# A macaron block (MoE, attention, MoE) on one core: fillers, residuals, v and the first weight splits moved at the stage borders, shared tiles two experts later

## The diff under test

Six things change. The shared tiles stand behind experts 15, 20, 25 and 29 instead of 13, 18, 23 and 28. The final results of a layer have eight rooms instead of six, so no load waits for a room. Before attention ScalarE and GpSimd split the first k and q weights ahead of the roots and copies of the rows, and ScalarE's roots of tiles 2 and 3 come behind the copies of tiles 0 and 1. TensorE issues the residuals and the v products between the four transpositions, with 14 fillers ahead of the first. The first projection uses bank 6 instead of bank 0. In the routings there are 10 new fillers behind the logits, in the second layer 10 more ahead of its transpositions, 18 instead of 12 behind the ranks, and 13 instead of 20 ahead of the experts.

```diff
-FIRST = (13, 18, 23, 28)
+FIRST = (15, 20, 25, 29)
-XG, YB, ZB = 4, 4, 6
+XG, YB, ZB = 4, 4, 8
...
-                   oT_all[:, :], probs_all[:, 0:TOP_K * D]]
+                   oT_all[:, :], probs_all[:, 0:TOP_K * D], v_all[:, :], xn_sb[:, 0:TOP_K, :].rearrange("p k d -> p (k d)")]
...
-        proj_bank = [bank[a] for a in (0, 3, 2, 1, 0)] + [bank[0]] * (len(order) - 5)
+        proj_bank = [bank[a] for a in (6, 3, 2, 1, 0)] + [bank[0]] * (len(order) - 5)
...
             for i in range(last):
-                if i >= ZB:
-                    sp.wait_ge(x_done, l * TT + i - ZB + 1)
-                sp.dma_start(z_sb[i % ZB], rows_of(l, i)).then_inc(z_in[l][i % ZB], 16)
+                sp.dma_start(z_sb[i], rows_of(l, i)).then_inc(z_in[l][i], 16)
...
             moe_pool(pool, 0)
-            split_rows(pool, 0)
-            split_rows(pool, 1)
+            for i in range(SB):
+                add_scaled(pool, 0, i)
             for key in splits(-1):
                 split_lo(pool, key)
-            split_rows(pool, 2)
-            split_rows(pool, 3)
+            for i in range(SB):
+                split_rows(pool, i)
...
+        def first_norms_act(act_e):
+
+            def turned(i):
+                transposed(act_e, 1, i, xT_ps[(TT + i) % 2][:, 0:D])
+
+            nc.scalar.activation(table_warm[:, 1:2], ones_e[:, 1:2], ACT.Sqrt)
+            for i in range(SB):
+                scale_results(act_e, 0, i)
+            for key in splits(-1):
+                split_hi(act_e, key)
+            root(act_e, 1, 0)
+            root(act_e, 1, 1)
+            for i in range(SB):
+                turned(i)
+                if i + 2 < SB:
+                    root(act_e, 1, i + 2)
...
+        def turn(pe, s, i):
+
+            n = s * TT + i
+            if n >= 2:
+                pe.wait_ge(xnT_copied, n - 1)
+            transpose_tile(pe, s, i, xT_ps[n % 2])
...
         def moe_pe(pe, l):
-            transpose_rows(pe, 2 * l, lambda i: logits(pe, l, i), l * SB)
+            first = l * SB
+            if l == 1:
+                keep_busy(10, bank[0])
+            for i in range(first, TT):
+                turn(pe, 2 * l, i)
+                if i > first:
+                    logits(pe, l, i - 1)
+            logits(pe, l, TT - 1)
+            keep_busy(10, bank[0])
...
             ins.then_inc(rank_mm, 1)
-            keep_busy(12)
+            keep_busy(18)
...
-            keep_busy(20)
+            keep_busy(13)
...
-            def beside(i):
-
-                if i == 2:
-                    residual(0)
-                if i == 3:
-                    residual(1)
-                    for p in projections(-1, None):
-                        project(p)
-
-            transpose_rows(pe, 1, beside, 0, SB)
+            def values(t):
+
+                pe.wait_ge(xnT_copied, TT + t + 1)
+                pe.wait_ge(kv_in, 32)
+                return project_values(("v", 0), t)
+
+            pe.wait_ge(y_copied, SLOT_TILES)
+            pe.wait_ge(z_in[0][1], 16)
+            keep_busy(14)
+            turn(pe, 1, 0)
+            turn(pe, 1, 1)
+            residual(0)
+            values(0)
+            turn(pe, 1, 2)
+            values(1)
+            turn(pe, 1, 3)
+            values(2)
+            residual(1)
+            values(3).then_inc(proj_mm, 1)
+            for p in projections(-1, None)[1:]:
+                project(p)
```

More of the change, by code:

```diff
@@ L525, in moe_pool, with add_scaled @@
             further_quads(pool, quads, alone, done)
-            for i in range(TT if l else SB):
-                pool.wait_ge(z_scaled, l * SB + i + 1)
-                nc.gpsimd.tensor_tensor(x_sb[:, i, :], x_sb[:, i, :], z_sb[i % ZB][:, TOP_K - 1, :], ALU.add).then_inc(x_part, 1)
+        def add_scaled(pool, l, i):
+            pool.wait_ge(z_scaled, l * SB + i + 1)
+            nc.gpsimd.tensor_tensor(x_sb[:, i, :], x_sb[:, i, :], z_sb[i][:, TOP_K - 1, :], ALU.add).then_inc(x_part, 1)
         def split_rows(pool, i):
@@ L582, in _ @@
             moe_pool(pool, 1)
+            for i in range(TT):
+                add_scaled(pool, 1, i)
         def split_hi(act_e, key):
@@ L620, in scale_results @@
         def scale_results(act_e, l, i):
-            act_e.wait_ge(z_in[l][i % ZB], 16 * (i // ZB + 1))
-            z = z_sb[i % ZB][:, TOP_K - 1, :]
+            act_e.wait_ge(z_in[l][i], 16)
+            z = z_sb[i][:, TOP_K - 1, :]
             nc.scalar.activation(z, z, ACT.Copy, scale=wgt[:, i, TOP_K - 1:TOP_K]).then_inc(z_scaled, 1)
@@ L642, in transposed, with norm_act @@
             ins.then_inc(xnT_copied, 1)
[L644 to L650, removed]
+        def first_norms_act(act_e):
[12 more added lines that the diff above has]
+                    root(act_e, 1, i + 2)
+        def norm_act(act_e, s, first=0):
             lag = 2 if s >= 1 else 1
[L652 to L655, removed]
+            for i in range(first, TT):
                 root(act_e, s, i)
                 if i - lag >= first:
[L658 to L662, removed]
+                    transposed(act_e, s, i - lag, xT_ps[(s * TT + i - lag) % 2][:, 0:D])
+            for i in range(TT - lag, TT):
                 transposed(act_e, s, i, xT_ps[(s * TT + i) % 2][:, 0:D])
@@ L705, in _ @@
             moe_act(act_e, 0)
-            norm_act(act_e, 1, 0, SB)
+            first_norms_act(act_e)
             copy_projected(act_e, ("v", 0))
@@ L972, in combine @@
                 dve.wait_ge(x_part, l * SB + i + 1)
-            return nc.vector.scalar_tensor_tensor(x_sb[:, i, :], z_sb[i % ZB][:, k, :], wgt[:, i, k:k + 1], x_sb[:, i, :],
+            return nc.vector.scalar_tensor_tensor(x_sb[:, i, :], z_sb[i][:, k, :], wgt[:, i, k:k + 1], x_sb[:, i, :],
                                                   ALU.mult, ALU.add)
@@ L1072, in _, with keep_busy @@
                             ins.then_inc(x_done, 1)
-        def keep_busy(count):
+        def keep_busy(count, unread=bank[7]):
             for _ in range(count):
-                nc.tensor.matmul(bank[7][:, 0:P], idle_ones[:], idle_ones[:], start=True, stop=True)
+                nc.tensor.matmul(unread[:, 0:P], idle_ones[:], idle_ones[:], start=True, stop=True)
         def transpose_tile(pe, s, i, xT):
@@ L1232, in attention_pe, with project_values @@
         def attention_pe(pe):
+            def project_values(p, t):
+                i = (p[1] // HKV) * SB + t
+                for k in range(KD):
+                    ins = nc.tensor.matmul(proj_bank[order.index(p)][:, t * DH:(t + 1) * DH], xnT[:, k, i * P:(i + 1) * P], wv_sb[:, k, :],
+                                           start=(k == 0), stop=(k == KD - 1))
+                return ins
             def project(p):
@@ L1237, in project @@
                 at = order.index(p)
-                if at == 4:
-                    pe.wait_ge(kv_copied, copied.index(("v", 0)) + 1)
-                elif at >= 5 and order[at - 1] in copied:
+                if at >= 5 and order[at - 1] in copied:
                     pe.wait_ge(kv_copied, copied.index(order[at - 1]) + 1)
@@ L1253, in project @@
                     for t in range(SB):
[L1254 to L1257, removed]
+                        ins = project_values(p, t)
                 else:
```

## The computation

```python
x = x + 0.5 * ffn(layernorm(x))       # 32 experts, top 4
x = x + attn(layernorm(x))            # 2 x 512 tokens, 16 heads, 4 kv heads, head size 128
x = x + 0.5 * ffn(layernorm(x))

# ffn
logits = x2d @ gate_w.T
rw, scores = softmax(logits), sigmoid(logits)
sel = top_k(scores, 4);  w = rw[sel] / rw[sel].sum()
# expert e: silu(x Wg[e]) * (x Wu[e]) Wd[e], 96 wide; and with 0.05 the chunk e // 2 of cWg, cWu, cWd, 128 wide

# attn: q, k, v = x wq, x wk, x wv; rope on q and k; scores decayed by head; out = o wo
```

## Where the time went without the edit

| | before |
|---|---|
| time, median of 3 | 603.84 us (602.82 to 605.83) |
| profiled execution | 598.9 us, span 597.2 us |
| TensorE (PE) busy | 516.6 us, 87% |
| VectorE (DVE) busy | 327.4 us, 55% |
| ScalarE (ACT) busy | 151.1 us, 25% |
| GpSimd (POOL) busy | 281.4 us, 47% |
| TensorE's granted clock, whole span | 0.926 |
| DMA | 97.24 MB, mean 163 GB/s |
| the chain that ended last | PE 59%, DVE 23%, DMA 6%, issue 6% |

### Its profile

How to read it: one execution, slowest core, us unless ns; L and a number is a source line. 1 busy time by engine, 2 the same in 40 slices (tenths; PEclk the granted TensorE clock), 3 DMA queues, 4 the chain that set the end, 5 groups by cost and what they waited for, 6 DMA issues and landing times.

```text
span 597.2 us, 10065 instructions
## 1 busy us (share of the span) xinstructions
PE 516.6 (87%) x3276; PEld 444.4 (74%) x3276; DVE 327.4 (55%) x1006; ACT 151.1 (25%) x413; POOL 281.4 (47%) x312
## 2 busy tenths in 40 slices
PE   8599999999068999999999999999668999999910
PEld 7488877787046888888888889888668887777710
DVE  6834433333256887865565857666574333333317
ACT  4102222222232223323223332322220222222211
POOL 0035666663245555555454545454103566666332
PEclk9679999999668999999999999999866999999965
DMA  7989996781632342223232323222394424678255
GB/s 225 325 250 331 325 330 221 269 282 58 219 138 72 97 128 67 90 71 88 55 89 69 87 76 96 80 77 57 101 364 169 142 90 152 217 277 272 72 208 175
DMA packets 54719, 97.24 MB, mean 163 GB/s; under 512 B 7424, under 2 KB 33280, under 8 KB 54656
## 3 DMA queue, kind: packets, MB, share of 16 engines
q1 hardware_dynamic: 45440, 75.49, 39.2%
q0 software_dynamic: 6912, 18.88, 9.5%
q10 hardware_dynamic: 2304, 2.10, 1.0%
HBM read 83.86 MB, written 12.58 MB: 161 GB/s over the span
## 4 chain that ended last, share of the span: by engine, by line
PE 59%; DVE 23%; DMA 6%; issue 6%; SPq 2%; POOL 1%; ACT 1%; DVEq 0%; POOLq 0%; ACTq 0%
PE bank L1177 8%; PE bank L1265 8%; PE bank L1172 8%; PE bank L1300 5%; PE bank L1196 4%; PE bank L1277 4%; PE bank L1198 4%; DVE shared L989 3%; DVE shared L990 3%; DVE shared L988 3%; PE bank L1144 3%; PE bank L1256 3%; DVE x_sb L973 3%; PE bank L1078 2%; PE bank L1297 2%
## 5 line engine op out<-in xcount | busy, mean ns | idle before, releaser
L490 POOL DMA_INDIRECT decay_all<-xn_dram,ids x72 | 69.8, 970 | 124.7 <-PE bank L1144 50.6
L929 DVE COPY oT_all<-bank 128x256 f32<-128x256 f32 x72 | 30.6, 425 | 136.1 <-PE bank L1144 113.8
L499 POOL DMA_INDIRECT z_dram<-probs_all,dest x72 | 70.3, 976 | 37.8 <-ACT probs_all L682 20.3
L561 POOL TENSOR_TENSOR shared<-shared 128x512 f32<-128x512 f32 x40 | 51.1, 1276 | 64.7 <-DVE shared L990 64.7
L1265 PE MATMUL bank<-split_sb 128*128 128x512 f32 x240 | 64.8, 406 | 1.2 <-DVE shared L990 0.6
L1177 PE MATMUL bank<-w_ch_sb,oT_all 128*128 128x256 f32 x256 | 65.7, 379 | 0.0
L674 ACT ACTIVATE rot<-bank 128x224 f32<-128x224 f32 x72 | 25.7, 357 | 149.7 <-PE bank L1177 144.7
L1172 PE MATMUL bank<-w_exp_sb,oT_all 128*128 128x192 f32 x256 | 55.1, 338 | 3.9 <-issue 1.8
L1172 PEld LDWEIGHTS bank<-w_exp_sb,oT_all 128*128 128x128 f32 x256 | 42.4, 189 | 17.1 <-DVE oT_all L929 9.9
L1313 PE MATMUL bank<-split_sb 128*128 128x256 f32 x384 | 53.4, 288 | 1.7 <-DVE split_sb L1008 1.7
L1277 PE MATMUL bank<-shared 128*128 128x256 f32 (+1 forms) x256 | 53.5, 332 | 1.6 <-POOL shared L561 1.6
(11 more groups left out here) (138 smaller groups left out, 942.2 us busy)
## 6 DMA issues: line engine op xcount, KB each, us to landing
shared<-w_up_piece SPq DMA_DIRECT2D x32, 448.0 KB
w_exp_sb<-w_exp SPq DMA_DIRECT2D x32, 384.0 KB, 9.4
shared<-w_down_piece SPq DMA_DIRECT2D x32, 256.0 KB
decay_all<-decay SPq DMA_DIRECT2D x32, 256.0 KB, 2.8
w_ch_sb<-w_ch SPq DMA_DIRECT2D x16, 384.0 KB, 9.9
shared<-z_dram SPq DMA_DIRECT2D x10, 512.0 KB, 5.5
wq_all<-wq SPq DMA_DIRECT2D x32, 128.0 KB, 2.0
wo_all<-wo SPq DMA_DIRECT2D x32, 128.0 KB, 2.0
```

Of the source, the lines that this page charges most:

```text
L490: pool.indirect_dma_start(out=xg[s], out_offset=None, in_=xn_dram[l][:, :], in_offset=bass.IndirectOffsetOnAxis(ap=ids[:, SEQ[t]:SEQ[t] + ...
L499: pool.indirect_dma_start(out=z_dram[l][:, :], out_offset=bass.IndirectOffsetOnAxis(ap=dest[:, SEQ[t]:SEQ[t] + 1], axis=0), in_=y_sb[s], i ...
L561: nc.gpsimd.tensor_tensor(dst, rope_a[r % 2], rope_b[r % 2], ALU.add).then_inc(roped, 1)
L929: nc.vector.tensor_copy(xgT[s], xT_ps[s][:, 0:D].rearrange("p (k t) -> p k t", k=KD)).then_inc(xgT_ready[s], 1)
```

## On the chip

Faster: a run takes 0.63% less time than it did.

The changed kernel is a little faster: 600.77 us against 603.9 us, ratio 0.9937 (95% interval 0.9914 to 0.996), or 3.1 us by the medians and 3.8 by the means. The ratio is that of the means and leaves out one slow execution of the changed kernel, 606.17 us. Timed twice more beside its variants it gave 0.996 (0.9933 to 0.9986) and 0.9923 (0.9894 to 0.9953).

The account below looks back on a forecast made before the run. TensorE was taken to bound the kernel nearly everywhere, busy 516.6 of 597.2 us. Gains of 4.6 + 1.1 + 1.6 + 0.5 = 7.8 us gave 596.2 us, between 592.5 and 600.2, with chance 0.87 of faster.

Parts of the forecast that it names:

- 7/20 of 6.95, that is 2.4 us, go, of which 2.3 lie on the path: Ahead of the experts: 13 fillers instead of 20 start them earlier, 4.6 us over both layers if the clock is up.
- The reverse case: Routings: new fillers delay both rank sums, shortened ones let experts start at 1.2 GHz; some 8 us, 605 us, slower 0.04.
- Border: Start of attention: residual and v work moves between the transpositions, 2.6 us, less about 1 us for later ones: 1.6 us.
- The wait for the first shared pieces: First shared tile: placed two experts later, its 1.1 us wait goes and the earlier start is kept; 1.1 us gained.
- The eight rooms: End of the layer: the eight rooms give nothing, since VectorE bounds the end.
- Clock kept up through the routings: Both routings: fillers that keep the clock up should give some 0.5 us.

## Review

### Why the prediction was wrong

The direction was right; the size, 7.6 us against a measured 3.1, was not. **The main cause:** a filler was priced at the mean of its block. A filler is an idle matmul of a tile of ones, recorded as two matmuls, and ahead of each expert stage 20 fillers became 13. That was to give 2.4 us a layer and gave 1.3 and 1.4, because the 14 matmuls that went ran at 2.4 GHz and those that stayed mostly at 1.2. Then, in the second layer, the 10 new fillers behind the logits ran at 1.2 GHz and held the rank sum back by 1.1 to 2.4 us after its input was ready, so that the stretch up to the rank sum is 1.2 us longer than before although its transpositions are faster. The profiles of all kernels with the old fillers (5), with the changed ones (9), and with the changed ones but none behind the second logits (4) show it, in means with their range:

| stretch | old | changed | changed, without fillers behind the second logits |
|---|---|---|---|
| start to first expert transposition | 38.9 us (38.3 to 39.4) | 37.5 us (36.4 to 38.7) | in the mean at the left |
| end of attention to second rank sum | 10.8 us (10.4 to 10.9) | 12.0 us (11.5 to 12.5) | 10.2 us (9.5 to 11.4) |
| members ready to second rank sum | 0.06 us (0.06) | 1.8 us (1.1 to 2.4) | 0.06 us (0.05 to 0.06) |
| last id product to second expert transposition | 6.2 us (5.7 to 7.0) | 4.8 us (4.4 to 5.1) | in the mean at the left |
| end of attention to second expert transposition | 30.6 us (30.3 to 31.6) | 30.0 us (29.4 to 30.8) | 28.5 us (27.9 to 29.9) |

Point by point:

- *"7/20 of 6.95, that is 2.4 us, go, of which 2.3 lie on the path", in both layers, 4.6 us.* This step failed by its size. A block of fillers is not worth its mean: this one begins at 1.2 GHz, and the last ones, which were removed, run at 2.4 (granted clock in the trace of before: 0.50 until 37 us, 1.00 from 38 to 39 us, where the block ends at 39.5). 40 filler matmuls took 6.95 us and 26 took 5.55, so 1.4 us went instead of 2.4. In the means of all profiles the first experts start 1.5 us earlier, of which 0.4 come from the routing ahead of the filler, and the second ones 0.6 us earlier after attention: 2.1 us.
- *The reverse case: fillers behind the logits at the low clock delay both rank sums.* I named it and gave it 4%, at 8 us together with late experts. Its first half came true in the second layer and, in a third of the profiles, a little in the first. In the first layer of the changed kernel the clock was up and 20 filler matmuls took 2.48 us, over before the members were ready; but in 5 of the 15 profiles with these fillers they took 4.4 to 4.6 us there and delayed the rank sum by 0.6 to 0.8 us. In the second layer 20 took 4.61 us at 1.2 GHz: members ready at 436.41 us, rank sum at 438.75. All nine profiles with these fillers show such a delay, 1.8 us in the mean, and none of the six without them does (0.06 us). The kernel that left them out and had 30 instead of 14 fillers at the border was 3.0 us faster than the changed one (598.34 against 601.38 us); the timing of either mending alone, both 0.9922 of before, can't be told from the changed kernel's 0.9937. The other new block in the second layer, 10 fillers ahead of the transpositions, seems to help: without the block behind the logits that stretch is 10.2 us in the mean where it was 10.8, but one of the four profiles has 11.4, and no run takes this block out alone. What I left out was this middle case, in which the fillers neither fail nor work but take back a part; it belonged into the likeliest sum.
- *Border: 2.6 us of residual and v move up, 1 us comes back by the later roots, 1.6 us gained.* This step failed too. The border alone measured 1.001 of before (0.9982 to 1.0038), which leaves no room for 1.6 us. From the scaling of the second room, a buffer of loaded results, to the k projection it takes 15.7 us with the change (7 profiles, 15.0 to 16.3) and 15.9 without (7 profiles, 14.9 to 16.8). The work moved up as forecast, 2.0 us instead of 4.8 from the start of the last transposition to the k projection, but that transposition came 2.0 us later in the trace. The clock fell to 1.2 GHz inside the first residual, which now stands ahead of the third transposition and took 1.80 us. With 30 instead of 14 fillers ahead, so that no idle time is left before the first transposition, the clock stays up, the residual takes 1.02 us and the stretch is 14.3 us (6 profiles): the gain I had forecast, but not in the kernel as it was changed. Counted from the last expert product instead, the same profiles show 0.7 us less than before. I had priced the moved work at the clock it needed and not at the one it would get.
- *The wait for the first shared pieces, 1.1 us, goes with the later place.* Right as a mechanism, but its 1.1 us were not there to be had: the later place alone does nothing (1.0016, and 0.9988 at the best). With the earlier start but the old place two of three kernels waited 3.5 and 3.6 us and then ran the shared tile at 1.2 GHz, a first expert stage of 117.4 and 116.3 us against 112.3 in the mean before; the third waited 0.6 us. With the new place and the earlier start none of 12 profiles had the wait. So the place is what keeps the earlier start: 2.9 us in the one pair timed side by side, though the changed kernel with the old place measured 0.9944, level with the changed kernel itself. As a term of its own I should have counted it at no more than half, for of four profiles with the old start and place only two had the wait.
- *The eight rooms (buffers for the results, before six) give nothing.* Right: 0.9955 without them and 0.996 with them.
- *Clock kept up through the routings, 0.5 us.* In the first layer it was (the rank sum's 8 matmuls took 0.66 us instead of 1.17), and from the rank sum to the id products it takes 8.13 us instead of 8.70. In the second it had fallen behind the transpositions, and these 8 matmuls took 1.07 us in the changed kernel's first profile and 0.66 to 0.97 in eight others.

The range ended 0.6 us below the measured 600.77 us, and the 87% were argued from terms of which each took its full value. All of this was visible before: the clock rose inside the filler that was to be shortened, the border's transpositions ran at 1.2 GHz (0.66 us for two), and the second routing ran at 0.50 for most of its length (430 to 443 us), so that a filler there had to be priced at 0.23 us a matmul (4.61 us for 20) and not at 0.12 (2.48 for 20).

The Trainium skill (TensorE: Matmul & The Clock Gate, What's actually happening) calls the slow clock the default state that activity lifts. These traces agree: in the changed kernel the 26 filler matmuls ahead of the experts passed at 0.50 before the clock read 1.00.

What stays open: the 2.1 us in the routings are read from profiles, and the timings of the parts do not add up to the whole. The fillers alone measured 0.9981 of before, fillers and shared tiles 0.9986 and 0.9989, 0.7 to 1.1 us where their stages had 2.1, while the whole measured 0.9923 to 0.996, although border and rooms alone were within 0.2% of before. The intervals are 0.3% wide to either side, so a part of this may be scatter.

### What to carry to other kernels

Price a filler by the clock at which its last matmuls run, and count the time for which it stands between an input that is ready and its product: behind the second layer's logits that was 1.8 us with little in return, at the border 0.6 us, repaid by the clock. If what follows the filler is the main work, the filler must last until the clock is up and until that work can begin: 8 instead of 13 fillers ahead of the experts cost 3.9 us. In that kernel's profile the clock had not risen in the second layer when the experts began, and in the first it had risen and fell again behind idle waits of 1.63 and 0.62 us. When a start is moved forward, look for the next transfer that has a fixed time, and move the work that needs it back by as much.

### What the runs showed that I had not expected

One profile of each kernel misled by more than the change was worth. An unchanged kernel gave spans of 597.2 and 599.9 us, with expert stages of 111.4 and 110.5 against 112.8 and 112.8 us; a kernel with only the border changed had 116.5 us in the second, where the clock fell to 1.2 GHz in the first tile. Apart from that, in these stages tiles take either 2.82 us or 3.0 to 3.5 us, in a pattern that differs between executions, and near the end of a stage one tile takes 3.7 to 4.7 us. In the slow tiles ScalarE and VectorE begin about 0.6 us later after the matmul whose result they wait for (VectorE's copy 1.03 instead of 0.42 us after the start of the transposition). The timeline of the kernel before has both kinds, a fast tile and then a slow one:

```profile
122.67 0.38 PE L1144 MATMUL bank<-ident_sb,decay_all 128*128 128x128 f32 x2
...
123.09 0.42 DVE L929 COPY oT_all<-bank 128x256 f32<-128x256 f32 x1 [1.36 <-PE bank L1144]
...
125.49 0.38 PE L1144 MATMUL bank<-ident_sb,decay_all 128*128 128x128 f32 x2
...
126.52 0.42 DVE L929 COPY oT_all<-bank 128x256 f32<-128x256 f32 x1 [2.25 <-PE bank L1144]
```

The traces do not say why, and no run here tried it. With some 15 slow tiles in each of the two expert stages, each some 0.4 us over 2.82, my estimate is 6 us a stage, more than this change gave.
